# Attention: the division of the value products on GpSimd instead of VectorE, with the reciprocals in SBUF

### What is the reference?

```python
scores = jnp.einsum('bhqd,bhkd->bhqk', q, k) / math.sqrt(Hd)     # Hd = 16
probs = jax.nn.softmax(scores, axis=-1)
out = jnp.einsum('bhqk,bhkd->bhqd', probs, v)
out = out.transpose(0, 2, 1, 3).reshape(B, L, D)
return out @ Wout + bout
```

### Which lines change?

The multiply by the reciprocal moves from VectorE's program to GpSimd's, at the place of `out_low` in each half. The reciprocals go to an SBUF tile instead of the bank AV. TensorE may write AV again once it is turned (`av_turned`). VectorE's `turn_back` of the first block stands behind `add_output` now.

```diff
-    o_rows = sb("o_rows", [P, H, DH])
+    inv_den, o_rows = sb("inv_den", [P, H, 1]), sb("o_rows", [P, H, DH])
...
@@ GpSimd
+            def divide(B):
+
+                pool.wait_ge(inv_ok, B + 1)
+                at_least(pool, back, B)
+                pool.tensor_tensor(o_rows[:], av_rows[:, :, 0:DH], inv_den[:].to_broadcast([P, H, DH]),
+                                   ALU.mult).then_inc(divided, 1)
...
             def half(G, b, parity):
                 if b == 0 and inside(G - 1):
+                    divide((G - 1) * PAIR + 1)
                     out_low((G - 1) * PAIR + 1, 1)
                 if b == 0 and inside(G) and at(G)[0].vo_bias:
                     add_bias(G)
                 if rope and b == 1 and inside(G + 1):
                     low_k(G + 1, 1 - parity)
                 if b == 1 and inside(G):
+                    divide(G * PAIR)
                     out_low(G * PAIR, 0)
@@ VectorE
             def turn_values(B):
 
                 dve.wait_ge(av_full, B * NQ + NQ)
+                at_least(dve, divided, B)
                 dve.transpose(av_rows[:].rearrange("p h e -> p (h e)"), AV[:]).then_inc(av_turned, 1)
...
-                dve.reciprocal(denominators(), av_rows[:, :, DH:DH + 1]).then_inc(inv_ok, 1)
-
-            def divide(B):
-
-                dve.wait_ge(inv_ok, B + 1)
-                dve.tensor_tensor(o_rows[:], av_rows[:, :, 0:DH], denominators().to_broadcast([P, H, DH]),
-                                  ALU.mult).then_inc(divided, 1)
+                dve.reciprocal(inv_den[:], av_rows[:, :, DH:DH + 1]).then_inc(inv_ok, 1)
@@ VectorE, first_half
                 if inside(G - 1):
-                    divide((G - 1) * PAIR + 1)
                     turn_back((G - 1) * PAIR + 1, 1)
@@ VectorE, second_half
-                if inside(G):
-                    divide(G * PAIR)
-                    turn_back(G * PAIR, 0)
...
                 if inside(G - 1):
                     add_output(G - 1)
+                if inside(G):
+                    turn_back(G * PAIR, 0)
@@ TensorE, weighted_values
-                at_least(pe, divided, G * PAIR + b)
+                at_least(pe, av_turned, G * PAIR + b)
```

More of the change, by code:

```diff
@@ L755, in step @@
         return (G * PAIR + b) * NQ + j
-    def denominators():
-        return AV[:, 0:H].rearrange("p (h e) -> p h e", e=1)
     def values_of(j):
```

### Where does the old version spend its time?

The page is one execution under the profiler, slowest core; times in us unless marked ns, Lnnn a source line. Parts: engine busy times, 40 slices in busy tenths (PEclk is TensorE's granted clock), DMA queues, the critical chain, the costliest instruction groups (busy, mean ns, idle before and its releaser), DMA issues. The chain is left out here.

```text
span 1267.9 us, 41371 instructions
## 1 busy us (share of the span) xinstructions
PE 1203.6 (95%) x15386; PEld 1054.3 (83%) x15386; DVE 999.7 (79%) x2464; ACT 822.4 (65%) x1719; POOL 412.7 (33%) x606
## 2 busy tenths in 40 slices
PE   8999999899988999999899999999999998899997
PEld 7878887699878999999777888877777776699997
DVE  7999999656665555565599999989999999588885
ACT  4778787455654554555487878777777785366653
POOL 2344342233212121120212222212222222298884
PEclk9999999899998999999999999999999999999999
DMA  7000000041101000000201000000000000000000
GB/s 256 2 3 0 0 1 3 1 132 33 34 10 34 2 0 0 1 1 1 63 2 69 0 0 1 3 18 20 20 20 22 17 11 3 18 18 25 30 30 34
DMA packets 17189, 29.69 MB, mean 23 GB/s; under 512 B 3792, under 2 KB 8016, under 8 KB 16688
## 3 DMA queue, kind: packets, MB, share of 16 engines
q1 hardware_dynamic: 17072, 28.10, 6.7%
HBM read 23.90 MB, written 4.19 MB: 22 GB/s over the span
## 5 line engine op out<-in xcount | busy, mean ns | idle before, releaser
L1117 DVE TENSOR_REDUCE a_row_max<-a_S 128x4 bf16<-128x512 f32 x384 | 241.0, 679 | 26.8 <-PE a_S L1369 14.4
L873 ACT ACTIVATE a_probs<-a_S 128x512 f32<-128x512 f32 x384 | 198.1, 606 | 12.3 <-PE a_S L1427 12.2
L833 POOL TENSOR_TENSOR all_odd_split<-a_o_cols,all_odd_split 128x256 fp32r<-128x256 f32 x96 | 71.2, 742 | 370.7 <-ACT all_odd_split L884 370.7
L188 POOL TENSOR_TENSOR all_var_eps<-all_moments,all_ln_eps 128x2 f32<-128x2 f32 x96 | 25.8, 268 | 301.4 <-DVE all_moments L183 259.3
L879 ACT ACTIVATE a_max_rows<-a_S 128x128 bf16<-128x128 f32 x96 | 26.7, 278 | 133.3 <-PE a_S L1418 133.1
L1361 PE MATMUL a_S<-a_qm_hi,all_odd_split 32*128 32x256 f32 x1536 | 94.3, 301 | 14.5 <-DVE a_row_max L1117 8.0
L1440 PE MATMUL a_AV<-a_probs,a_v_pad 128*32 128x128 f32 x3072 | 104.9, 277 | 0.7 <-issue 0.5
L1361 PEld LDWEIGHTS a_S<-a_qm_hi,all_odd_split 32*128 32x128 f32 x1536 | 69.8, 183 | 35.8 <-issue 18.7
L106 PE MATMUL c_OUT<-all_odd_split,c_h_hi 128*128 128x256 f32 x512 | 95.1, 284 | 0.9 <-DVE all_x_res L2082 0.9
L1440 PEld LDWEIGHTS a_AV<-a_probs,a_v_pad 128*32 128x32 f32 x3072 | 78.3, 110 | 15.3 <-issue 2.2
L2204 POOL TENSOR_TENSOR d_scaled_hid<-d_hid,all_odd_weights 128x512 f32<-128x512 f32 x64 | 81.4, 1293 | 7.6 <-ACT d_hid L2236 6.8
(11 more groups left out here) (308 smaller groups left out, 3743.3 us busy)
## 6 DMA issues: line engine op xcount, KB each, us to landing
all_cx<-in_ctx_turned SPq DMA_DIRECT2D x32, 256.0 KB, 2.7
out_x<-all_x_res SPq DMA_DIRECT2D x16, 256.0 KB, 2.0
all_x_res<-in_x SPq DMA_DIRECT2D x7, 512.0 KB, 7.7
b_routed_wi<-in_L_ffn_wi_W SPq DMA_DIRECT2D x1, 1024.0 KB, 5.2
b_routed_wo<-in_L_ffn_wo_W SPq DMA_DIRECT2D x1, 1024.0 KB, 6.9
all_even_weights<-in_L_ffn_W_fc SPq DMA_DIRECT2D x1, 1024.0 KB, 4.9
all_even_weights<-in_L_ffn_W_proj SPq DMA_DIRECT2D x1, 1024.0 KB, 6.8
a_a_raw<-in_L_attn_Wqkv SPq DMA_DIRECT2D x3, 256.0 KB, 3.1
```

Source lines behind the costliest of these rows:

```text
L833: pool.tensor_tensor(o_lo[:, b], o_cols[b][:], f32(o_hi[:, b]), ALU.subtract).then_inc(olo_ok, 1)
L873: act.activation(probs[:, b * NQ + j, :], S2[j][:], ACT.Exp, scale=DH ** -0.5).then_inc(exp_ok, 1)
L1117: dve.tensor_reduce(row_max[:, j, 0:QH], S1[j][:].rearrange("p (h k) -> p h k", h=QH), AXX, ALU.max).then_inc(max_ok, 1)
```

### How fast was the old version?

| | |
|---|---|
| time, median of 3 | 1270.47 us (1269.7 to 1273.05) |
| profiled execution, its time and its span | 1269.67 us, 1267.9 us |
| busy: PE, PEld | 1203.6 us (95%), 1054.3 us (83%) |
| busy: VectorE (DVE) | 999.7 us (79%) |
| busy: ScalarE (ACT) | 822.4 us (65%) |
| busy: GpSimd (POOL) | 412.7 us (33%) |
| mean granted TensorE clock | 0.988 of full speed |
| stage a0 (steady part, 60 to 230 us of 170) | PE 161.9, DVE 161.9, ACT 131.4, POOL 66.3 us busy |
| first pass of a1 (620 to 830 us, 210) | PE 200.3, DVE 197.3, ACT 165.9, POOL 45.9 us busy |
| PE waited for the row maxima (L1418, L1361) | 10.0 us in 14 waits, 8.0 us in 13 |
| the division, L1133 | x96, 0.41 us each |

### Did it help?

Slower: a run takes 4.6% more time than it did.

| | before | changed |
|---|---|---|
| median of 6 runs each | 1271.92 us (1269.7 to 1276.71) | 1330.82 us (1328.52 to 1332.77) |
| span of the profiled execution | 1267.9 us | 1326.7 us |
| VectorE busy | 999.7 us | 968.6 us |
| GpSimd busy | 412.7 us | 466.4 us |
| PE waited for the row maxima (scores, turn of the maxima) | 8.0, 10.0 us | 51.1, 8.6 us |

The ratio is 1.0464 (95% interval 1.0443 to 1.0484): slower by 59 us. The two landmarks place all of it. The stage behind a0 starts 58.8 us later, the stage behind a1 also 58.8 us later, and so does the end: all is lost in a0, and both passes of a1 keep their time.

A forecast was written before the change was run, and what follows sets the result against it. TensorE was taken as nearly gapless in the attention passes, VectorE close behind. 15 x 2.7 = 41 us, less 1 elsewhere, gave 1270.5 + 40 = 1310.5; a lower clock made it 1312 us, range 1298 to 1345.

The forecast's parts named there:

- The main cause: First attention stage: GpSimd's division waits behind the next group's low_k, so turn back and row maxima start later.
- Where it falls: Nearly nothing in the second attention stage's two passes; 2.7 us in each of fifteen of the first stage's sixteen groups.
- The 0 to -3 us that I allowed for the second stage: Second turn of a group, second stage: the output add covers the wait for the division; 0 to -3 us.
- The size of the wait: First stage: scores released at 137.0 instead of 134.29, 2.7 us in each group, 15 x 2.7 = 41 us.
- the division was priced at 0.74 us: Division on GpSimd, first stage: taken as 0.74 us, the time of a GpSimd operation on 128x256, ending at 134.6.
- nothing in the rest of the group to give the delay back: First stage: no later slack recovers the 2.7 us, since TensorE is dense until the next exponentials.
- The step that was too small: First stage: TensorE, idle about 3 us per group, may get a lower clock afterwards; raises 1310.5 to 1312 us.
- The way to the other side: Steady loop: division not behind low_k, 0.41 us freed in 96 turns cuts the 18 us of waits; about 1262 us; faster 0.03.

### Why was the prediction right, and which term was too small?

**The main cause.** In the first attention stage, whose keys are rotated, GpSimd's program had the subtraction `low_k` of the next group ahead of the division. `low_k` can only run after ScalarE's last exponentials and the high part of the keys. In one group of the changed kernel the reciprocals were ready at 121.1 us, `low_k` started at 124.55 and the division only at 125.79, 4.7 us after its data were ready. VectorE stood 3.07 us in front of the turn back, with the row maxima that release TensorE's next scores behind it. With the division put ahead of `low_k`, and nothing else altered, the kernel took 1270.3 us beside 1270.0 before: the whole loss of 59 us is that order. About 40 us of it are the waits themselves and 19 us the lower clock that TensorE is granted behind them. With the division left on VectorE and only a wait for `low_k` put in front of the turn back, it took 1330.5 us: the order alone makes the whole loss.

**Where it falls.** Said: nearly nothing in the two passes of the second attention stage, all in fifteen groups of the first. Right. The stage behind the first one starts 58.8 us late, and so does every later one. The 0 to -3 us that I allowed for the second stage was 0.

**The size of the wait.** Said: scores 2.7 us later in each of 15 groups, 41 us. Right: with nine matmuls of ones on TensorE in each wait, whose results nobody reads and which hold the clock up, the kernel took 1311.9 us, 1.0315 times as long as before, or 40 us more. The trace has it directly too: from the start of `low_k` to the scores it was 1.63 us before and is 4.25 us in the changed kernel, 2.6 us more. One part was a little off: the division was priced at 0.74 us, by another GpSimd operation, and took 0.62. And there was nothing in the rest of the group to give the delay back, as said.

**The step that was too small.** I wrote "a little more if TensorE, idle for about 3 us in each group, is granted the lower clock afterwards", and added 1.5 us for it, to 1312. The clock did fall after the wait of each group and cost 19 us, about 1.2 us a group: 1.0464 of before against 1.0315 with the clock held. The 17.5 us by which this term was too small are nearly the whole distance from 1312 to the measured 1330.8. No sum led to the upper end of the range, 1345, so that the range of 1298 to 1345 still held the time was in part luck. The trace of before had what was needed to price the clock. Near the end of the first stage it shows TensorE's waits (timeline) and the granted clock behind them (windows; the clock is the third number from the end):

```profile
229.28 0.39 PE L1361 MATMUL a_S<-a_qm_hi,all_odd_split 32*128 32x256 f32 x4 [1.14 <-DVE a_row_max L1117]
...
232.13 1.39 PE L1352 MATMUL a_S<-a_km,a_q_hi 32*128 32x256 f32 x8 [0.93 <-ACT a_probs L873]
...
248.69 1.65 PE L106 MATMUL a_FA<-all_odd_split 128*128 128x256 f32 x6 [2.09 <-POOL all_odd_split L833]
```
```profile
232.00:234.00 2.00, 1.87 (x10) 1.37 (x11) 0.23 (x1) 2.00 (x5) 0.00 (x0) 0.93 0.00 0
234.00:236.00 2.00, 2.00 (x7) 1.55 (x6) 1.93 (x4) 0.28 (x1) 1.65 (x2) 0.50 0.00 0
236.00:238.00 2.00, 2.00 (x35) 1.16 (x33) 1.16 (x2) 0.00 (x0) 0.39 (x1) 0.71 0.00 0
...
246.00:248.00 2.00, 0.61 (x6) 0.40 (x4) 1.35 (x3) 0.42 (x1) 0.08 (x1) 0.85 0.00 0
248.00:250.00 2.00, 1.31 (x6) 1.31 (x7) 0.00 (x0) 0.00 (x0) 0.64 (x1) 0.50 0.00 0
```

In the three windows from 232 to 238 the clock takes 2 x (0.07 + 0.50 + 0.29) = 1.7 us of TensorE's full speed. Once in each of 15 groups that is up to 26 us, an estimate from these rows; 19 us were measured.

The Trainium skill, page "TensorE: Matmul & The Clock Gate", section "HAM oscillation — how this bites in real kernels", describes the same pattern, a pause that comes back in every iteration so that each burst starts cold and the transition is paid each time. By that rule the clock had to be paid 15 times and not once; the trace agrees, with a fall to 0.50 behind each of fifteen waits and a mean clock of 0.89 from 60 to 230 us, against 1.00 before.

**The way to the other side.** I gave as the strongest rival that the 0.41 us taken off VectorE in 96 turns would shorten TensorE's waits for maxima, to 1262 us. It does not, even with the division put ahead of `low_k`: VectorE was busy for 967.4 us instead of 999.7 and the time was 0.9995 (0.9982 to 1.0007) of before. TensorE's 18.0 us of waits for the maxima fell by only 3.3 us, to 14.7, and the time did not follow. VectorE's freed time mostly reappears as waits of its own for TensorE's output product: from 1.8 to 12.4 us in the first stage of that kernel, and from 3.0 to 17.4 us in the second stage of the changed one. Why most of TensorE's waits for the maxima stayed was not examined.

### What carries over to other kernels?

When work moves to an engine with idle time, look at what stands ahead of it in that engine's own program and when that can run. GpSimd was busy for 33% of the span before, and still its division came 4.7 us after its data in one group, since its idle time was a wait for the data of an earlier instruction of its program. Then look at what stands behind the consumer, on every engine that it feeds: here the maxima on VectorE and a normalisation on ScalarE both stood behind one turn back. And where the new wait makes TensorE pause in every iteration, read the granted clock behind such pauses in the trace, several short ones close together too, and price it per iteration.

### What did the runs show of the hardware?

The granted clock fell to the 1.2 GHz level behind an idle time of 2.9 us of TensorE that came once in a group of about 17 us otherwise densely filled; matmuls of ones for 2.27 us of it kept the clock at 1.00 and made the kernel 19 us faster, though nothing reads what they compute. About 0.75 us of idle time was left there.

One long wait is not needed for the fall. With VectorE's turn back put behind the three maxima in the first stage, TensorE's waits in one group were 0.34, 0.43 and 1.25 us close together, and the clock fell to 0.50 as well (mean 0.91 from 60 to 230 us).

The multiply of 128x256 took 0.41 us on VectorE and 0.62 us on GpSimd, 1.5 times as long; on VectorE it read the reciprocals from the bank AV, on GpSimd from SBUF. The Trainium skill, "GPSIMD Engine Reference", section "4.1 Engine selection", has about 2 times for two-input operations; the measurement decides for this shape.
